# Second attention stage: POOL fetches the expert rows ahead of the query/key split, and the next batch's queries and keys are projected in slot 1 of the odd step and sent in that same step

## The chip, the cores and the metric

The kernel runs on one core of a Trainium2 chip. The metric is the device time of one execution in microseconds, from three executions of the kernel before (median 2278.39 us, lowest 2264.25, highest 2281.68). The engines are named as in the profile: PE (TensorE, matrix multiplications), DVE (VectorE), ACT (ScalarE), POOL (GpSimd) and SP (SyncE, which here issues nearly all DMAs). Each engine works through its own list of instructions in order and waits on semaphores.

## The reference, cut to what matters

Two transformer layers act on x of shape (16, 256, 128): each is a layer norm, an attention, and a mixture of experts that reads the same normed input; both results are added to x. The change lies in the second layer's attention, with relative positions:

```python
q, k, v = qkv[0] / sqrt(8), qkv[1], qkv[2]              # 16 heads of 8
score = einsum('bhqd,bhkd->bhqk', q, k) + einsum('bhqd,qkd->bhqk', q, pe_k)
attn  = softmax(score, axis=-1)                          # 256 x 256 for each head
ctx   = einsum('bhqk,bhkd->bhqd', attn, v) + einsum('bhqk,qkd->bhqd', attn, pe_v)
x = x + ctx @ W_out + b_out + experts_out                # experts_out: two gated rows for each token
```

`pe_k` and `pe_v` are tables of 129 rows, looked up by the clipped distance of key and query. The experts' outputs were computed earlier and lie in DRAM (`eo`); the attention stage fetches for each token the two rows that its gates name and adds them.

## The kernel before, in words

The stages run one after the other: first norm, first experts, first attention, second norm and gating, tables, second experts, and last the second attention (`attn1_stage`), which holds all edits.

That stage walks 32 **steps** s, two for each of the 16 batches: an even step (`it` = 0) handles the first 128 queries of a batch, an odd one (`it` = 1) the other 128. The first four steps are written out, the other 28 are a loop of four steps on each engine. A step has eight **slots** hp = 0 to 7, each for two heads. In a slot PE multiplies scores of its own step (`key_scores`, tile `a1ps_S`) and relative scores of the *next* step (`rel_scores`, `a1ps_R`), and transposes weights that are two slots old (`a1ps_T`). DVE adds the relative part and takes the maxima (`a1Pm`), ACT exponentiates, and copies the relative scores out (`a1Rt`). Between them PE does for the tile one step back the value products (`rel_values` in slots 2 to 5, `weigh` in 3 to 6, `folds` in 7), and for the tile two steps back the output product (`project_out`, L1273, slot 1), which waits for DVE's `divide` (`a1cT`, in slot 0).

The relative scores are skewed through DRAM by quarters of two slots: SP's `send_band` (L1528, `skew<-a1Rt`) waits for ACT, `fetch_band` (L1537, `a1Sb<-skew`) waits for the send. DVE needs a quarter of a step before its first slot.

Queries and keys of the batch after next come by a longer way. PE multiplies them (`project_qk`, L906, tile `a1ps_p`) in slot 6 of each odd step; ACT adds biases (`keep_qk`, L915 to L917, `a1qkf`); POOL splits each float into three bf16 parts (`split_qk`, five operations on lines L928 and L934, `a1prt` and `a1low`); SP writes them to DRAM (`send_parts`, L941, `parts<-a1prt`) at the end of its odd step; and in the following even step SP reads them back in the layout that the scores need (`stack`, L953 and L955, `a1stk<-parts`), in three fills of five DMAs: ahead of the sends of quarter 0, 1 and 2. PE waits for all fifteen before the first relative scores of the odd step after that.

Four more pieces take part. POOL's `copy_x` (L1491) copies the next input for the value projection. POOL's `gather(s - 2)` (L1496 to L1501) copies the row numbers of the tile two steps back and issues two indirect DMAs into `a1rows`; it waits until DVE has used the rows before. DVE's `combine(s - 2)` (L1428), the last thing in slot 7 of its step, waits for these rows and adds them to x. DVE's `keep_v` (L1383, slot 0 of odd steps) copies the projected values out of `a1ps_p`, which also holds every other one of the relative value products (`rel_values` with odd k).

The order on POOL in an odd step is: `copy_x`, `split_qk`, `gather`. In an even step there is only `gather`.

Of the kernel before, what the change touches and what calls it, by code (L numbers as in the profile page):

```python
# [63 lines left out]
def up(n):  # L64

    return max(n, 0) if isinstance(n, int) else n
# [813 lines left out]
STACK = 16 * PARTS * (2 + PARTS)  # L880
# [234 lines left out]
def attn1_stage(nc, front, x_all, xnT_all, a, gates, slot_ids, ident, one, bias_q, bias_k, bias_v, rel_st, tabs, pick, fold, ones_row):  # L1115
# [3 lines left out]
    skew, parts = a["skew"], a["parts"]  # L1119
# [3 lines left out]
    with Pool(nc) as m:  # L1123
# [59 lines left out]
        with nc.Block() as block:  # L1183
            @block.tensor
            def _(pe):
                def project_qk(n):

                    pe.wait_ge(sm["v_ready"], up(n - 1))
                    pe.wait_ge(sm["X_ready"], up((n - 2) * 8 + 4))
                    pe.wait_ge(sm["qk_ready"], n)  # L1190
                    multiply_qk(nc, front, ps_p, xnT_all, n)

# [34 lines left out]
                def rel_values(s, b, it, k):  # L1227

                    pe.wait_ge(sm["X_ready"], up(s * 4 + k - 1))
                    if k == 1:  # L1230

                        pe.wait_ge(sm["v_ready"], b + 1)
                        pe.wait_ge(sm["qk_ready"], b + (2 if it == 0 else 3))
                    if k == 0:
                        pe.wait_ge(sm["Ta_ready"], (s + 1) * 4)
                        pe.wait_ge(sm["Tv_ready"], (s + 1) * 4)
                    for n in range(2):
                        ig = 2 * k + n
                        use = [(t, jt) for t, (i2, jt, g2) in enumerate(TABLES) if (i2, g2) == (it, ig)]
                        for q, (t, jt) in enumerate(use):  # L1240
                            ins = nc.tensor.matmul(ps_X[k % 2][:, n, :, :], tabs[:, t, :], PT[it][:, jt, :, ig * GI:(ig + 1) * GI],  # L1241
                                                   start=(q == 0), stop=(q == len(use) - 1))
                    ins.then_inc(sm["X_done"], 1)
# [32 lines left out]
                def step(r, i):  # L1276
                    s = r * 4 + i
                    it, par = tile_of(i)
                    nit, npar = tile_of(i + 1)
                    pit = 1 - it  # L1280
                    behind = tiles_behind(r, i)
                    prev_b = r * 2 + par - (1 if it == 0 else 0)
                    for hp in range(HP):
                        key_scores(s, it, par, hp)
                        if it == 1 and hp == 0:
                            pe.wait_ge(stacked[npar], (r + 1 + (1 if i == 3 else 0)) * STACK)
                        rel_scores(s + 1, nit, npar, hp)
                        if hp >= LAG:
                            transposes(s, hp - LAG)
                        elif behind >= 1:  # L1290
                            transposes(s - 1, hp + HP - LAG)
                        if behind >= 2 and hp == 1:
                            project_out(s - 2)
                        if behind >= 1:
                            if hp == 2:
                                reciprocals(s - 1)
                            if 2 <= hp < 6:
                                rel_values(s - 1, prev_b, pit, hp - 2)
                            if 3 <= hp < 7:
                                weigh(s - 1, prev_b, pit, hp - 3)  # L1300
                            if hp == 7:
                                folds(s - 1)
                        if it == 1 and hp == 6:
                            project_qk(r * 2 + par + 2)
                        if it == 0 and hp == 7:
                            project_v(r * 2 + par)

# [16 lines left out]
            @block.scalar  # L1324
            def _(act):
                def keep_R(s, hp):
                    act.wait_ge(sm["R_done"], s * HP + hp + 1)
                    if hp % PQ == 0:

                        act.wait_ge(skew_in[hp // PQ], s * 16)  # L1330
                    nc.scalar.activation(Rt[:, hp, :, :], ps_R[:, :, :].rearrange("p n c -> p c n"), ACT.Copy).then_inc(sm["R_ready"], 1)  # L1331

                def exponentials(s, it, hp):
                    for h in (2 * hp, 2 * hp + 1):
                        act.wait_ge(sm["S_ready"], s * H1 + h + 1)
                        nc.scalar.activation(Pm[:, place(h), :], Pm[:, place(h), :], ACT.Exp, bias=nmx[it][:, h:h + 1], scale=-1.0,  # L1336
                                             accum_out=den[it][:, h:h + 1]).then_inc(sm["P_ready"], 1)

                def keep_rdT(s):
                    act.wait_ge(sm["rdT_done"], s + 1)  # L1340
                    act.wait_ge(sm["cT_ready"], s)
                    nc.scalar.activation(rdT[:, :], rdT_ps, ACT.Copy).then_inc(sm["rdT_ready"], 1)

                def keep_T(s, it, k):
                    act.wait_ge(sm["T_done"], s * HP + k + 1)
                    act.wait_ge(sm["c_done"], up(s - 1))
                    nc.scalar.activation(PT[it][:, :, 2 * k:2 * k + 2, :].rearrange("p j h i -> p h j i"), ps_T[k % 2][:, :, :, :],
                                         ACT.Copy).then_inc(sm["Ta_ready"], 1)

                def step(r, i):  # L1350
                    s = r * 4 + i
                    it, par = tile_of(i)
                    behind = tiles_behind(r, i)
                    for hp in range(HP):
                        keep_R(s + 1, hp)
                        exponentials(s, it, hp)
                        if hp % 2 == 0:
                            if hp >= LAG:
                                keep_T(s, it, hp - LAG)
                            elif behind >= 1:  # L1360
                                keep_T(s - 1, 1 - it, hp + HP - LAG)
                        if behind >= 1 and hp == 2:
                            keep_rdT(s - 1)
                        if it == 1 and hp == 6:
                            keep_qk(nc, act, front, ps_p, bias_q, bias_k, r * 2 + par + 2)

                for hp in range(HP):
                    keep_R(0, hp)
                steps(act, step)
                keep_T(last, 1, HP - LAG)  # L1370
                keep_rdT(last)
# [114 lines left out]
            @block.gpsimd  # L1486
            def _(pool):
                def copy_x(n):

                    pool.wait_ge(sm["v_done"], n)  # L1490
                    nc.gpsimd.tensor_copy(xb[:, :], xnT_all[:, bass.ds(n * T, T)]).then_inc(sm["xb_ready"], 1)  # L1491

                def gather(s):

                    pool.wait_ge(sm["combined"], s)
                    nc.gpsimd.tensor_copy(ids[:, :, :], slot_ids[:, :, bass.ds(s, 1)]).then_inc(sm["ids_ready"], 1)  # L1496
                    pool.wait_ge(sm["ids_ready"], s + 1)

                    nc.gpsimd.tensor_tensor(pool_taker[:, :], one[:, :], one[:, :], ALU.mult)
                    for k in range(2):  # L1500
                        nc.gpsimd.indirect_dma_start(  # L1501
                            out=rows[:, k, :], out_offset=None, in_=a["eo"],
                            in_offset=bass.IndirectOffsetOnAxis(ap=ids[:, k, :], axis=0)).then_inc(sm["rows_in"], 16)

                def step(r, i):
                    it, par = tile_of(i)
                    if it == 1:

                        copy_x(r * 2 + par + 1)
                        split_qk(nc.gpsimd, pool, front, one, r * 2 + par + 2, stacked[1 - par], (r + 1 + par) * STACK)  # L1510
                    if tiles_behind(r, i) >= 2:
                        gather(r * 4 + i - 2)

                pool.wait_ge(sm["loaded"], 16 * 4)
                pool.wait_ge(sm["cleared"], 1)
                copy_x(0)
                steps(pool, step)
                gather(last - 1)
                gather(last)

            @block.sync
            def _(sp):
# [18 lines left out]
                def step(r, i):  # L1541
# [14 lines left out]
                    fill(2)  # L1556
                    send_band(s + 1, nit, 2)
                    fetch_band(s + 1, nit, 1)
                    send_band(s + 1, nit, 3)
                    fetch_band(s + 1, nit, 2)  # L1560
                    if it == 1:
                        send_parts(sp, front, parts, r * 2 + par + 2)

                sp.wait_ge(stacked[0], STACK)
                send_parts(sp, front, parts, 1)
# [112 lines left out]
```

## Time and profile before

| what | value |
|---|---|
| median of three runs (lowest to highest) | 2278.39 us (2264.25 to 2281.68) |
| the profiled execution: its time, its span | 2281.45 us, 2279.8 us |
| mean granted TensorE clock, as a share of full | 0.884 |
| busy: PE, DVE, ACT, POOL | 1821.5, 887.0, 770.7, 441.4 us |
| the second attention stage | from about 1370 us to the end |
| distance between two projections (L915, first and last start 1409.6 and 2236.8 us, sixteen of them) | 55.15 us on average |

The profile is one execution. A row of the timeline gives an instruction's start, its duration, engine, line, operation, and what it writes and reads; a bracket behind it gives how long its engine stood idle just before and which event ended that. "issue" in such a bracket means that the trace shows no event that was waited for. DMA rows on SP are the time of issuing, not of the transfer. The windows give busy times in a stretch, the granted TensorE clock (1.00 is 2.4 GHz, 0.50 is 1.2 GHz), and the mean busy share of the 16 DMA engines.

### The profile page before, as it was taken

How to read it: one execution, taken by the hardware profiler on the slowest of the kernel's cores; microseconds unless marked ns; L12 is line 12 of the kernel's file. 1: busy time of each engine (PE TensorE's matmuls, PEld its weight loads, DVE VectorE, ACT ScalarE, POOL GpSimd, SP SyncE). 2: the span in 40 equal slices, each digit the busy share in tenths (PEclk: the TensorE clock that was granted, in tenths of full speed). 3: DMA queues.
4: the chain of work that ended last, by engine and by line, in shares of the span. 5: the costliest groups of instructions: out<-in, count | busy, mean ns of one | idle time of the engine just before them, and what ended most of it. 6: DMA issues, size and time to landing. Idle time of an engine off the chain costs nothing. (4 is left out here: it accounts for less than half of the span.)

```text
span 2279.8 us, 41554 instructions
## 1 busy us (share of the span) xinstructions
PE 1821.5 (80%) x13308; PEld 1360.8 (60%) x13308; DVE 887.0 (39%) x2802; ACT 770.7 (34%) x2089; POOL 441.4 (19%) x621
## 2 busy tenths in 40 slices
PE   3789999999999999515999977677777676767675
PEld 3567777777777777402555545455555555555553
DVE  3323333333333333461222225344444454445442
ACT  1331222222222222101222226454555455545551
POOL 1001111111111111156000001222222222222222
PEclk9898999999999999657999988787878788878887
DMA  1009200000000000033222226655555565556563
GB/s 51 33 0 65 48 0 0 0 0 0 0 0 0 0 0 0 1 102 118 89 83 83 83 73 185 182 162 159 165 156 169 153 174 164 164 157 174 161 166 102
DMA packets 249060, 195.00 MB, mean 86 GB/s; under 512 B 81395, under 2 KB 237902, under 8 KB 248901
## 3 DMA queue, kind: packets, MB, share of 16 engines
q1 hardware_dynamic: 240070, 179.07, 30.0%
q0 software_dynamic: 5376, 12.44, 1.9%
q10 hardware_dynamic: 3456, 1.57, 0.3%
q8 instruction: 76, 1.25, 0.2%
q14 instruction: 82, 0.67, 0.1%
HBM read 113.56 MB, written 79.31 MB: 85 GB/s over the span
## 5 line engine op out<-in xcount | busy, mean ns | idle before, releaser
L1336 ACT ACTIVATE a1Pm<-a1Pm,a1nmx 128x256 f32<-128x256 f32 x512 | 254.3, 501 | 190.2 <-DVE a1nmx L1398 190.2
L1398 DVE CUSTOM_DVE_ANT_0 a1Pm<-a1ps_S,a1Sb 128x256 f32<-128x256 f32 x512 | 195.9, 421 | 227.6 <-issue 223.0
L587 DVE TENSOR_TENSOR a0MT<-a0ps_M,mask 128x384 f32<-128x384 f32 x256 | 142.8, 558 | 313.4 <-PE a0ps_M L500 313.4
L551 ACT ACTIVATE a0qk<-a0ps_qk 128x512 f32<-128x512 f32 x128 | 76.5, 597 | 430.9 <-PE a0ps_qk L476 430.9
L1331 ACT ACTIVATE a1Rt<-a1ps_R 128x384 f32<-128x384 f32 x264 | 128.9, 488 | 228.7 <-PE a1ps_R L1205 216.0
L1224 PE MATMUL a1ps_T<-ident,a1Pm 128*128 128x128 f32 x1024 | 172.3, 295 | 0.2 <-ACT a1Pm L1336 0.2
L1273 PE MATMUL a1ps_c<-a1w_out,a1cT 128*128 128x128 f32 x64 | 18.9, 387 | 189.4 <-DVE a1cT L1413 189.4
L846 DVE TENSOR_TENSOR f1hid<-f1ge,f1ps_b 128x512 f32<-128x512 f32 x96 | 66.0, 687 | 263.6 <-PE f1ps_b L788 263.6
L584 DVE TENSOR_TENSOR a0AT<-a0ps_A,mask 128x384 f32<-128x384 f32 x256 | 130.9, 553 | 65.7 <-PE a0ps_A L485 65.7
L498 PE MATMUL a0ps_M<-a0AT 128*128 128x256 f32 x512 | 153.2, 381 | 0.0
L476 PE MATMUL a0ps_qk<-xnT_all,a0w_qk 128*128 (+1 forms) x512 | 145.1, 406 | 2.5 <-POOL a0w_qk L453 2.5
L453 POOL TENSOR_TENSOR a0w_v<-a0w_in,one 128x128 f32<-128x128 f32 x128 | 51.1, 399 | 435.0 <-PE a0ps_v L492 435.0
L1273 PEld LDWEIGHTS a1ps_c<-a1w_out,a1cT 128*128 128x128 f32 x64 | 12.9, 252 | 194.2 <-DVE a1cT L1413 194.2
L1224 PEld LDWEIGHTS a1ps_T<-ident,a1Pm 128*128 128x128 f32 x1024 | 126.6, 153 | 2.7 <-ACT a1Pm L1336 0.5
L1205 PE MATMUL a1ps_R<-rel_st,a1stk 72*128 72x192 bf16 x528 | 95.9, 267 | 40.1 <-ACT a1Rt L1331 17.1
L1214 PE MATMUL a1ps_S<-a1stk 72*128 72x256 bf16 x512 | 108.7, 297 | 19.5 <-issue 19.5
L1241 PE MATMUL a1ps_X<-a1PT,tabs 128*128 128x256 f32 x384 | 123.7, 472 | 0.0
L796 PE MATMUL f1ps_o<-f1wo,f1hid 128*128 128x128 f32 (+1 forms) x768 | 111.6, 291 | 5.1 <-DVE f1hid L846 5.1
L796 PEld LDWEIGHTS f1ps_o<-f1wo,f1hid 128*128 128x128 f32 (+1 forms) x768 | 95.1, 190 | 23.1 <-DVE f1hid L846 6.2
L499 PEld LDWEIGHTS a0ps_M<-a0AT 128*128 128x128 f32 x512 | 97.4, 190 | 13.2
L787 PE MATMUL f1ps_a<-f1xT,f1w 128*128 128x512 f32 x192 | 101.3, 609 | 0.7 <-ACT f1xT L813 0.7
L476 PEld LDWEIGHTS a0ps_qk<-xnT_all,a0w_qk 128*128 128x128 f32 x512 | 87.8, 191 | 23.3 <-issue 3.0
(248 smaller groups left out, 3461.7 us busy)
## 6 DMA issues: line engine op xcount, KB each, us to landing
skew<-a1Rt SPq DMA_DIRECT2D x132, 384.0 KB, 3.6
a1Sb<-skew SPq DMA_DIRECT2D x131, 384.0 KB, 4.1
a1stk<-parts SPq DMA_DIRECT2D x102, 192.0 KB
f1w<-in_L_ffn_w_kernel SPq DMA_DIRECT2D x32, 344.0 KB, 3.4
parts<-a1prt SPq DMA_DIRECT2D x18, 576.0 KB, 2.8
a1stk<-parts SPq DMA_DIRECT2D x153, 64.0 KB
f1wo<-in_L_ffn_wo_kernel SPq DMA_DIRECT2D x16, 320.0 KB, 4.3
slots<-zeros SPq DMA_DIRECT2D x8, 512.0 KB, 15.1
```

What stands on the lines that cost most here:

```text
L476: ins = nc.tensor.matmul(ps_qk[:, i, :], w_qk[:, i, :], xnT_all[:, bass.ds(b * T, T)], start=True, stop=True)
L498: nc.tensor.matmul(ps_M[h][:, 0:T], AT[h][:, 0:P], AT[h][:, 0:T], start=True, stop=True)
L584: nc.vector.tensor_tensor(AT[h][:, :], ps_A[h][:, 0:HB], mask[:, :], ALU.mult).then_inc(A_ready, 1)
L587: nc.vector.tensor_tensor(MT[h][:, :], ps_M[h][:, 0:HB], mask[:, :], ALU.mult).then_inc(M_ready, 1)
L787: nc.tensor.matmul(ps_a[u % 2][0:n, :], w0[i][:, u * P:u * P + n], xT[i][:, :], start=True, stop=True).then_inc(a_done, 1)
L796: ins = nc.tensor.matmul(ps_o[i][:, s, :], hid[0:n, c, s * P:(s + 1) * P], wo[i][0:n, c, :], start=(c == 0), stop=(c == HC - 1))
L1214: ins = nc.tensor.matmul(ps_S[hp % 2][:, n, :], stk[par][:, 0, h, it * P:(it + 1) * P], stk[par][:, 1 + it, h, :], start=True, stop=True)
L1224: ins = nc.tensor.transpose(ps_T[k % 2][:, n, jt, :], Pm[:, place(2 * k + n), jt * P:(jt + 1) * P], ident[:, :])
L1241: ins = nc.tensor.matmul(ps_X[k % 2][:, n, :, :], tabs[:, t, :], PT[it][:, jt, :, ig * GI:(ig + 1) * GI], start=(q == 0), stop=(q == len(u ...
L1331: nc.scalar.activation(Rt[:, hp, :, :], ps_R[:, :, :].rearrange("p n c -> p c n"), ACT.Copy).then_inc(sm["R_ready"], 1)
L1336: nc.scalar.activation(Pm[:, place(h), :], Pm[:, place(h), :], ACT.Exp, bias=nmx[it][:, h:h + 1], scale=-1.0, accum_out=den[it][:, h:h + 1 ...
L1398: nc.vector.tensor_tensor_reduce(out=Pm[:, place(h), :], in0=ps_S[hp % 2][:, n, :], in1=bias_of(it, hp, n), scale=-1.0, scalar=3.0e38, op0 ...
```

## The change

In each odd step:

- POOL does `gather` ahead of `split_qk` instead of behind it.
- PE does `project_qk` in slot 1, ahead of `project_out`, instead of in slot 6, and ACT does `keep_qk` in slot 1. The projection's wait for DVE's value picks is lowered to those of the batches before, since `a1ps_p` is not yet in use by this batch; the first odd product that follows (`rel_values` with k = 1) now waits for the copies of this projection.
- SP does `send_parts` ahead of the last quarter's `send_band` and `fetch_band` instead of behind them.

```diff
                 def project_qk(n):
                     pe.wait_ge(sm["v_ready"], up(n - 1))
-                    pe.wait_ge(sm["X_ready"], up((n - 2) * 8 + 4))
+                    pe.wait_ge(sm["X_ready"], up((n - 2) * 8))
...
                     if k == 1:
                         pe.wait_ge(sm["v_ready"], b + 1)
-                        pe.wait_ge(sm["qk_ready"], b + (2 if it == 0 else 3))
+                        pe.wait_ge(sm["qk_ready"], b + 3)
...
+                        if it == 1 and hp == 1:
+                            project_qk(r * 2 + par + 2)
                         if behind >= 2 and hp == 1:
                             project_out(s - 2)
...
-                        if it == 1 and hp == 6:
-                            project_qk(r * 2 + par + 2)
...
-                        if it == 1 and hp == 6:
+                        if it == 1 and hp == 1:
                             keep_qk(nc, act, front, ps_p, bias_q, bias_k, r * 2 + par + 2)
...
                         copy_x(r * 2 + par + 1)
-                        split_qk(nc.gpsimd, pool, front, one, r * 2 + par + 2, stacked[1 - par], (r + 1 + par) * STACK)
                     if tiles_behind(r, i) >= 2:
                         gather(r * 4 + i - 2)
+                    if it == 1:
+                        split_qk(nc.gpsimd, pool, front, one, r * 2 + par + 2, stacked[1 - par], (r + 1 + par) * STACK)
...
                     fetch_band(s + 1, nit, 1)
+                    if it == 1:
+                        send_parts(sp, front, parts, r * 2 + par + 2)
                     send_band(s + 1, nit, 3)
                     fetch_band(s + 1, nit, 2)
-                    if it == 1:
-                        send_parts(sp, front, parts, r * 2 + par + 2)
```

POOL, the fourth of the steps that are written out (odd; - is the kernel before, + the changed one): L1491 is the copy, L928 and L934 the split, L1496 to L1501 the fetching of the rows.

```order
 L1501 DMA a1rows<-eo,a1ids 128x128 x2
 L1491 COPY a1xb<-xnT_all 128x256
+L1496 COPY a1ids<-slot_ids 128x2
+L1499 TENSOR_TENSOR a1pool_taker<-one 128x1
+L1501 DMA a1rows<-eo,a1ids 128x128 x2
 L928 TENSOR_TENSOR a1prt<-a1qkf,one 128x768
 L934 TENSOR_TENSOR a1low<-a1qkf,a1prt 128x768
...
 L934 TENSOR_TENSOR a1low<-a1low,a1prt 128x768
 L928 TENSOR_TENSOR a1prt<-a1low,one 128x768
-L1496 COPY a1ids<-slot_ids 128x2
-L1499 TENSOR_TENSOR a1pool_taker<-one 128x1
-L1501 DMA a1rows<-eo,a1ids 128x128 x2
```

The two indirect DMAs and what leads to them move ahead of all five operations of the split.

PE, the same step: L906 is the projection, L1273 and L1274 the output product, L1253 `weigh`.

```order
 L1224 MATMUL a1ps_T<-ident,a1Pm 128x128 x4
+L906 MATMUL a1ps_p<-xnT_all,a1w_in 128x256 x2
 L1273 MATMUL a1ps_c<-a1w_out,a1cT 128x128
 L1274 MATMUL a1ps_c<-a1b_out,ones_row 128x128
...
 L1253 MATMUL a1ps_c<-a1PT,a1vx 32x128 x8
-L906 MATMUL a1ps_p<-xnT_all,a1w_in 128x256 x2
 L1214 MATMUL a1ps_S<-a1stk 128x256 x2
 L1205 MATMUL a1ps_R<-rel_st,a1stk 128x192 x2
```

The projection moves from behind slot 6's last product to ahead of the output product of slot 1.

SP, the last part of an odd step in the loop and the start of the even step after it, with what each DMA waits for; of before:

```order
L1537 DMA a1Sb<-skew 128x2x384 [waits a1skew_out1]
L1526 REGISTER_ALU
L1528 DMA skew<-a1Rt 128x2x384 [waits a1R_ready]
L1537 DMA a1Sb<-skew 128x2x384 [waits a1skew_out2]
L940 REGISTER_ALU
L941 DMA parts<-a1prt 128x2304 [waits a1split]
L946 REGISTER_ALU
L953 DMA a1stk<-parts 24x16x256 [waits a1parts_out]
```

and of the change (whose lines L1530 and L1539 are the L1528 and L1537 of before):

```order
L1539 DMA a1Sb<-skew 128x2x384 [waits a1skew_out1]
L940 REGISTER_ALU
L941 DMA parts<-a1prt 128x2304 [waits a1split]
L1528 REGISTER_ALU
L1530 DMA skew<-a1Rt 128x2x384 [waits a1R_ready]
L1539 DMA a1Sb<-skew 128x2x384 [waits a1skew_out2]
L946 REGISTER_ALU
L953 DMA a1stk<-parts 24x16x256 [waits a1parts_out]
```

The parts go out one quarter earlier, so a send and a fetch now stand behind their wait, and they no longer stand directly ahead of the first fill.

## Rows read from the trace of the kernel before

**Rows 1.** The waits of the whole span: in total us, times, longest us.

```profile
DVE x_all L1428 <- DMA a1rows<-eo,a1ids: 192.8, 16, 13.2
PE a1ps_c L1273 <- DVE a1cT L1413: 189.4, 16, 13.6
```

**Rows 2.** The timeline of POOL in one odd step (start, us, engine, line).

```profile
1995.85 0.39 POOL L1491 COPY a1xb<-xnT_all 128x256 f32 x1 [16.80 <-PE a1ps_p L1198]
2016.33 1.47 POOL L928 TENSOR_TENSOR a1prt<-a1qkf,one 128x768 bf16<-128x768 f32 x1 [20.09 <-ACT a1qkf L917]
...
2024.85 1.02 POOL L1501 DMA_INDIRECT a1rows<-eo,a1ids  x1
```

**Rows 3.** The timeline of DVE in the same odd step.

```profile
1996.98 1.14 DVE L1383 TENSOR_TENSOR a1vx<-a1ps_p,bias_v 128x64 f32<-128x64 f32 x8
...
2029.65 0.35 DVE L1428 SCALAR_TENSOR_TENSOR x_all<-a1rows,gates,x_all 128x128 f32 x1 [13.09 <-DMA a1rows<-eo,a1ids]
```

**Rows 4.** The timeline of PE: that odd step and the even step behind it.

```profile
1997.38 0.39 PE L1273 MATMUL a1ps_c<-a1w_out,a1cT 128*128 128x128 f32 x2
...
2000.18 0.30 PE L1269 MATMUL a1ps_c<-ident,a1rrep 128*128 128x128 f32 x1 [0.84 <-DVE x_all L1418]
...
2013.79 1.13 PE L906 MATMUL a1ps_p<-xnT_all,a1w_in 128*128 x4 [0.39 <-DVE a1X L1407]
...
2015.67 1.08 PE L1261 MATMUL a1ps_c<-a1X,fold 128*32 128x128 f32 x32
...
2035.56 0.80 PE L1273 MATMUL a1ps_c<-a1w_out,a1cT 128*128 128x128 f32 x2 [13.31 <-DVE a1cT L1413]
...
2041.94 0.38 PE L1214 MATMUL a1ps_S<-a1stk 72*128 72x256 bf16 x2
```

**Rows 5.** The timeline of PE: the same stretch of the stage's first unstalled even step.

```profile
1413.21 0.39 PE L1273 MATMUL a1ps_c<-a1w_out,a1cT 128*128 128x128 f32 x2
...
1417.20 0.38 PE L1214 MATMUL a1ps_S<-a1stk 72*128 72x256 bf16 x2
```

**Rows 6.** The timeline of PE: another odd step, from L1269 to the folds.

```profile
1836.73 0.30 PE L1269 MATMUL a1ps_c<-ident,a1rrep 128*128 128x128 f32 x1 [0.84 <-DVE x_all L1418]
...
1850.55 1.08 PE L1261 MATMUL a1ps_c<-a1X,fold 128*32 128x128 f32 x32
```

**Rows 7.** The timeline of PE: waits for DMAs, and for ACT, in the first three steps.

```profile
1392.35 0.50 PE L1205 MATMUL a1ps_R<-rel_st,a1stk 72*128 72x192 bf16 x2 [7.99 <-DMA a1stk<-parts]
...
1431.95 0.50 PE L1205 MATMUL a1ps_R<-rel_st,a1stk 72*128 72x192 bf16 x2 [4.89 <-ACT a1Rt L1331]
...
1441.07 0.50 PE L1205 MATMUL a1ps_R<-rel_st,a1stk 72*128 72x192 bf16 x2 [4.31 <-DMA a1stk<-parts]
```

**Rows 8.** The timeline of SP: the third step's first fill, then the odd step of rows 2.

```profile
1421.71 0.78 SPq L953 DMA_DIRECT2D a1stk<-parts  x2
...
2010.11 0.47 SPq L1537 DMA_DIRECT2D a1Sb<-skew  x1
...
2016.97 1.56 SPq L1537 DMA_DIRECT2D a1Sb<-skew  x1
2024.34 0.34 SPq L941 DMA_DIRECT2D parts<-a1prt  x1
```

**Rows 9.** Windows: us, PE, PEld, DVE, ACT, POOL busy (x count), clock, DMA share, GB/s.

```profile
1996.00:2051.00 55.00, 37.40 (x331) 28.27 (x333) 23.36 (x106) 25.87 (x84) 12.53 (x14) 0.78 0.55 151
2036.00:2041.00 5.00, 5.00 (x19) 3.97 (x19) 2.31 (x11) 4.04 (x14) 0.00 (x0) 0.50 0.61 178
1425.00:1428.00 3.00, 2.06 (x37) 1.23 (x26) 0.21 (x1) 0.00 (x0) 0.00 (x0) 1.00 0.97 262
```

**Rows 10.** Window and timeline of DVE while POOL splits, and the same copy later.

```profile
1410.89:1418.90 8.01, 5.46 (x27) 1.00 0.36 101
...
1413.76 0.40 DVE L1436 COPY a1rrep<-a1rden 128x128 f32<-128x128 f32 x1
...
2036.40 0.23 DVE L1436 COPY a1rrep<-a1rden 128x128 f32<-128x128 f32 x1
```

## The prediction

> **What bounds the kernel now.** I read the list of waits first, then the timelines of one odd step of the second attention on POOL, DVE, PE and SP, then windows. The reader is to see in the waits that DVE stood 192.8 us in 16 waits for the experts' rows, and PE 189.4 us in 16 waits for DVE's `a1cT` [rows 1]. They are one stall seen twice. In the odd step POOL copies at 1995.85, stands idle until the projection's copies come, splits from 2016.33, and issues the rows only at 2024.85 [rows 2]; DVE, at the end of slot 7, waits 13.09 us for them until 2029.65 [rows 3]; PE, two slots into the next step, waits 13.31 us until 2035.56 [rows 4]. So the rows wait behind a split that waits for slot 6. An even step has no split and no such wait. Spread over the 15 odd steps from the fourth step on, PE's total is 12.6 us each.
>
> Two things come with the stall. PE comes out of it slow: from the output product to the scores of slot 3 it takes 2041.94 - 2035.56 = 6.38 us [rows 4], and 1417.20 - 1413.21 = 3.99 us where no stall went before [rows 5]; the granted clock is 0.50 in the first stretch [rows 9] and 1.00 in the second [rows 10], after an idle PE and a busy one. And the parts leave late: SP sends them at 2024.34, over seven microseconds after its last fetch at 2016.97 [rows 8].
>
> **The change part by part**, against the profiled execution's 2281.45 us, which lies 3.06 above the median.
>
> *Rows ahead of the split.* POOL is free at the start of the odd step (its copy at 1995.85 [rows 2]) and the rows before were used at the end of the step before, so the issue moves from 29 us into the step to about 3 us, with slot 7 some 20 us in. From issue to use there were 4.8 us (2024.85 to 2029.65 [rows 2, 3]). The wait goes whole: **-189.4**. What is late next is PE itself: the junction from even to odd step has no wait for `a1cT`, and the odd-to-even one becomes like it.
>
> *PE's clock behind the stall.* 6.38 - 3.99 = 2.39 us in each of 15 even steps: **-35.9**. Bounds: none of it, if the clock stays low for another reason, to all.
>
> *The parts earlier.* In the first batches the fills came so late that PE waited 4.89 us for ACT (which stood behind late bands) and 4.31 for the fills themselves [rows 7]; the first fill was issued at 1421.71 [rows 8], ten microseconds into its even step. Both go: **-9.2**. The 7.99 us at 1392.35 belongs to parts made before this stage and stays.
>
> *Projection in slot 1.* It now waits for `keep_v`, which ends at 1996.98 + 1.14 = 1998.12 [rows 3], where PE would be at 1997.38 [rows 4]: 0.8 us with the semaphore. Queued behind it on PE are the output product, slot 2's scores and the reciprocals; the latter waited 0.84 us for DVE anyway [rows 4], and that is now covered, as is the 0.39 us before the old place. Its own 1.13 us [rows 4] only moves. 0.8 - 0.84 - 0.39 = -0.43, 16 times: **-6.9**. Without those covers it would cost 0.8 times 16 = 13. ACT's three copies move with it; the product that waits for them is two slots later.
>
> *Split and parts.* The split started 2.54 us after the projection did (2013.79 to 2016.33 [rows 4, 2]) and ended about 8 us later (SP's send at 2024.34 [rows 8]). With the projection at 1998.2 it runs from 2000.7 to 2008.7. SP reaches the send right behind its fetch at 2010.11 [rows 8]. So the send that now stands ahead of the last band waits for nothing; if the split were 4 us longer, that band would be held, and it has half a step until its use. Cost 0, covered by that distance.
>
> The split now runs while DVE is at work. In the first batch it did so already: DVE was busy for 5.46 of the 8.01 us, and one copy of it took 0.40 us there instead of 0.23 [rows 10]; no other row of DVE in that window is longer than its like elsewhere. So I price it at 0.17 us off the path: 0. The Trainium skill (GPSIMD Engine Reference, "Key points") says that GpSimd shares its SBUF interfaces with VectorE and contends with instructions in a two-port mode or with two SBUF inputs. That rule speaks against the change, since by it part of DVE's work would stand still during the split; the one stretched copy agrees with it, the operations that read PSUM do not show it.
>
> *DMA in the even step.* This is the uncertain term. Before, the first fill and its issue fell into the stall; now all three fills and the bands share the even step. In the third step, where everything was issued in a row, it took from 1421.71 [rows 8] to 1441.07 [rows 7], 19.4 us, until PE had its fills, with the DMA engines 0.97 busy [rows 9]. Now the first fill comes about 0.5 us after the step's start (SP's last fetch at 2016.97, PE's folds over at 2016.75 [rows 8, 4]), so the fills would be in 19.9 us after it. PE needs them about 18 us after it, an estimate from odd steps: 2000.18 - 1995.85 - 0.84 = 3.5 us to L1269 [rows 4, 2], 14.90 - 1.13 - 0.39 = 13.4 to the folds' end without the projection [rows 6, 4], and about 1 us of value projection and first scores. So up to 2 us late. The same room is taken when PE's clock dips: an odd step took 2015.67 + 1.08 - 2000.18 = 16.57 us from L1269 to the folds' end [rows 4] and another 1850.55 + 1.08 - 1836.73 = 14.90 [rows 6]; even steps may get the same 1.67 us. The two overlap: I take 1.8 us for each of 15 even steps, **+27**. Bounds: 0, and the 9.2 us of the first batch, 138 in all. I stay near the low end because the first fill is ten microseconds earlier than there; the mean load bears it: 0.55 of 55 us [rows 9] is 30 us of DMA for two steps of some 41.
>
> *Loop turns.* PE's idle time at the turns of its loop is not part of the waits for `a1cT` and stays as it is: 0.
>
> Sum: 2281.45 - 189.4 - 35.9 - 9.2 - 6.9 + 27 = **2067**; less the 3 to the median, about **2065 us**.
>
> **The rivals.**
>
> *DMA becomes the bound* (chance 0.12): each even step loses what the first batch lost, 9.2 us. Then neither the 9.2 of gain nor PE's clock comes, so 2281.45 - 189.4 - 6.9 + 138 = 2223, or 2187 if the clock does rise. For it: 0.97 busy. Against: in the even steps after that no wait of PE for a fill is in the list.
>
> *POOL and DVE exclude each other* (0.05): DVE's 5.46 us [rows 10] wait in each odd step, 15 times 82, 2067 + 82 = 2149. Against: the unchanged operations just named. It is the rule cited above taken in full.
>
> *Slower than before* (0.03): in every even step the bands and fills queue as at the stage's start, with all three waits of rows 7, 17.2 us, 258 in 15; 2281.45 - 189.4 - 6.9 + 258 = 2343. It decides from a loss of (189.4 + 6.9) / 15 = 13.1 us per even step on. For it: the transfers of two steps then have a fourth less time. Against: the 30 us of load in 41.
>
> *The rows don't come earlier* (0.03): `gather` is itself held by a wait that the trace hides, behind the copy, say. Then only the split's moving counts, and with it a shorter stall comes later: within 1% of 2278. Against: POOL's copy ran right at the step's start.
>
> *More than forecast* (0.07): fills fully hidden and no dips, 2040, or 2037 at the median.
>
> Forecast: 0.70.
>
> **How the numbers follow.** Likeliest 2065. Low end: 2037, less 12 because runs of before lie down to 2264: 2025. High end: 5 us lost in each even step in place of 1.8, 48 more, and half of the clock's gain, 18 more, gives 2131; I take 2140. Outside are then the exclusion, the slower case and the one without gain, 0.11, and some three quarters of the DMA rival, 0.09: 0.20 together. Faster by over 1% (about what a measurement of this kernel tells from no change): 0.70 + 0.12 + 0.05 + 0.07 = 0.94; within 1%: 0.03; slower: 0.03.
>
> **What would show it.** Right: DVE's wait for the rows gone from the list; PE's longest waits no longer for `a1cT`; the distance of two projections 41 to 42 us in place of 55; `a1qkf` written some 5 us into the odd step, and SP's parts right behind its third fetch; X products at the full clock in even steps. Wrong: PE waiting for `a1stk` or ACT for `a1Sb` in even steps (DMA); long DVE rows beside the split (exclusion); a wait of PE for `a1vx` far above 0.8 us at L906, with the rows behind it late.

## The result and the profile after

The changed kernel takes 2074.75 us (median of nine runs, 2068.72 to 2078.43). The kernel before, run beside it on the same chips, takes 2276.48 us (ten runs, 2264.25 to 2281.68). The ratio is 0.9116, with a 95% interval of 0.9098 to 0.9135. The forecast was 2065 us, ten microseconds less. The profiled execution of the changed kernel took 2070.52 us, against 2281.45 before: 210.9 us less.

The page of the changed kernel: span, busy times, DMA share in 40 slices (in tenths), and the main DMA queue.

```profile
span 2068.9 us, 41547 instructions
...
PE 1781.5 (86%) x13308; PEld 1343.2 (65%) x13308; DVE 888.5 (43%) x2802; ACT 767.1 (37%) x2089; POOL 441.8 (21%) x621
...
DMA  1108600000000000000442222167877778777885
...
q1 hardware_dynamic: 240070, 179.07, 34.0%
```

PE runs the same 13308 matrix multiplications as before, in 1781.5 us instead of 1821.5: 40.0 us less at a higher clock (granted 0.924 of full on average, 0.884 before). The other 170.9 us were time in which PE stood still. In the last 14 slices, which are the changed stage, the DMA engines are 0.7 to 0.8 busy but in the first and the last one.

The waits of the changed kernel (engine, instruction, what it waited for: total us, times, longest us), to be held against [rows 1]:

```profile
PE a1ps_R L1205 <- DMA a1stk<-parts: 45.2, 10, 7.6
PE a1ps_S L1214 <- issue: 25.3, 6, 4.5
...
DVE a1taker L1395 <- DMA a1Sb<-skew: 18.7, 8, 9.1
...
PE a1ps_p L906 <- DVE a1vx L1383: 4.4, 6, 0.7
PE a1ps_c L1269 <- DVE x_all L1418: 0.5, 1, 0.5
PE a1ps_c L1273 <- DVE a1cT L1413: 0.4, 1, 0.4
```

and of the kernel before, for the fills:

```profile
PE a1ps_R L1205 <- DMA a1stk<-parts: 12.3, 2, 8.0
```

PE's 189.4 us for `a1cT` are 0.4. The largest that is left to PE in this stage is the wait for the fills, `a1stk`: 45.2 us, 12.3 before. The second is PE's idle time at the turns of its loop (L1214, "issue"), 25.3 us in six turns, 19.5 before.

POOL in one odd step of the changed kernel, against [rows 2]:

```profile
1896.62 0.39 POOL L1491 COPY a1xb<-xnT_all 128x256 f32 x1 [21.59 <-PE a1ps_p L1198]
...
1897.56 1.00 POOL L1501 DMA_INDIRECT a1rows<-eo,a1ids  x1
...
1901.66 1.47 POOL L928 TENSOR_TENSOR a1prt<-a1qkf,one 128x768 bf16<-128x768 f32 x1 [1.84 <-ACT a1qkf L917]
```

PE in the same step, and SP (whose first row is the first fill of an even step three steps earlier), against [rows 4, 8]:

```profile
1899.05 1.12 PE L906 MATMUL a1ps_p<-xnT_all,a1w_in 128*128 x4 [0.73 <-DVE a1vx L1383]
1900.01 0.38 PE L1273 MATMUL a1ps_c<-a1w_out,a1cT 128*128 128x128 f32 x2
```

```profile
1830.00 0.97 SPq L953 DMA_DIRECT2D a1stk<-parts  x2
...
1909.66 0.47 SPq L1539 DMA_DIRECT2D a1Sb<-skew  x1
1910.25 0.42 SPq L941 DMA_DIRECT2D parts<-a1prt  x1
```

The rows are issued a microsecond into the step, 17 us ahead of their use; the split starts five microseconds into the step; the parts leave right behind the third fetch, with no wait. All three go as the prediction described.

What is late now is the fill. PE from one even step's start through the odd step to the next even step's start:

```profile
1828.36 1.08 PE L1261 MATMUL a1ps_c<-a1X,fold 128*32 128x128 f32 x32
...
1851.98 0.50 PE L1205 MATMUL a1ps_R<-rel_st,a1stk 72*128 72x192 bf16 x2 [4.55 <-DMA a1stk<-parts]
...
1857.92 0.27 PE L1269 MATMUL a1ps_c<-ident,a1rrep 128*128 128x128 f32 x1
...
1870.15 1.08 PE L1261 MATMUL a1ps_c<-a1X,fold 128*32 128x128 f32 x32
...
1875.41 0.60 PE L1214 MATMUL a1ps_S<-a1stk 72*128 72x256 bf16 x2 [4.18 <-issue]
```

Windows of the changed kernel: us, busy us of PE, PEld, DVE, ACT, POOL (x count), clock, DMA share, GB/s.

```profile
1826.00:1852.00 26.00, 21.32 (x260) 16.29 (x261) 17.72 (x82) 16.88 (x56) 5.01 (x9) 0.95 0.93 235
1811.00:1852.00 41.00, 35.59 (x390) 27.38 (x388) 27.93 (x130) 28.24 (x93) 15.37 (x19) 0.97 0.83 220
...
1875.40:1880.00 4.60, 4.59 (x21) 3.81 (x22) 2.90 (x14) 3.31 (x11) 0.00 (x0) 0.50 0.81 176
1852.00:1857.00 5.00, 5.00 (x22) 4.28 (x22) 1.82 (x8) 3.75 (x13) 0.00 (x0) 0.57 0.76 251
```

The even step begins with the folds' end at 1829.44, and PE wants the fills 18.0 us later (1851.98 - 4.55 = 1847.43), as forecast. They come 22.5 us after the step's start, not 19.9, with the DMA engines 0.93 busy. The loop turns every four steps, at the start of an even step: there PE stands for 4.18 us, from the folds' end at 1871.23 to 1875.41, and at the end of that step it finds its fills there. The nine waits for fills after the first batch's old one (7.6) are 2.8 to 6.0 us long, and all are at the ends of even steps without a turn. Behind either pause the clock falls: from 0.97 over the two steps ahead to 0.50 (the level of 1.2 GHz) behind the turn and 0.57 behind the fill.

### The profile page after: what moved, and what is told of

Its sections match the earlier page's. It is cut to its first block and busy times, and to the rows that moved or that the text cites. A ratio compares the mean times of both kernels' runs of the same rounds, so it can differ in the third digit from the quotient of the medians.

```text
span 2068.9 us, 41547 instructions
## 1 busy us (share of the span) xinstructions
PE 1781.5 (86%) x13308; PEld 1343.2 (65%) x13308; DVE 888.5 (43%) x2802; ACT 767.1 (37%) x2089; POOL 441.8 (21%) x621
## 5 line engine op out<-in xcount | busy, mean ns | idle before, releaser
L1398 DVE CUSTOM_DVE_ANT_0 a1Pm<-a1ps_S,a1Sb 128x256 f32<-128x256 f32 x512 | 196.1, 421 | 161.2 <-issue 156.7
L1205 PE MATMUL a1ps_R<-rel_st,a1stk 72*128 72x192 bf16 x528 | 96.9, 269 | 66.5 <-DMA a1stk<-parts 45.2
L1214 PE MATMUL a1ps_S<-a1stk 72*128 72x256 bf16 x512 | 108.4, 296 | 25.3 <-issue 25.3
L1205 PEld LDWEIGHTS a1ps_R<-rel_st,a1stk 72*128 72x128 bf16 x528 | 51.4, 105 | 89.7 <-issue 45.9
L1241 PE MATMUL a1ps_X<-a1PT,tabs 128*128 128x256 f32 x384 | 101.4, 404 | 0.0
L484 PE MATMUL a0ps_A<-a0qk 64*128 64x256 f32 x512 | 91.3, 430 | 11.0 <-ACT a0qk L551 11.0
```

The source lines that it names most:

```text
L1205: ins = nc.tensor.matmul(ps_R[:, n, :], stk[par][:, 0, 2 * hp + n, it * P:(it + 1) * P], rel_st[:, it, :], start=True, stop=True)
L1214: ins = nc.tensor.matmul(ps_S[hp % 2][:, n, :], stk[par][:, 0, h, it * P:(it + 1) * P], stk[par][:, 1 + it, h, :], start=True, stop=True)
L1398: nc.vector.tensor_tensor_reduce(out=Pm[:, place(h), :], in0=ps_S[hp % 2][:, n, :], in1=bias_of(it, hp, n), scale=-1.0, scalar=3.0e38, op0 ...
```

## The experiments

The change has three parts: **gather** (POOL's order), **project** (projection in slot 1, with its waits) and **send** (parts ahead of the last band). The first four runs leave parts out. The kernel before took 2282.96 us beside them, 6.5 us more than beside the changed kernel, so differences between such groups of runs are good to a few microseconds.

**The gather alone.** Edit: only the hunk of POOL.

```diff
+                    if tiles_behind(r, i) >= 2:
+                        gather(r * 4 + i - 2)
                     if it == 1:
                         split_qk(...)
-                    if tiles_behind(r, i) >= 2:
-                        gather(r * 4 + i - 2)
```

> Only the order on POOL is changed (rows ahead of the split); projection in slot 6 and the parts sent at the end of the odd step, as before. Theory A (what pays is that parts and rows both leave early, and the projection's slot sets that): the wait for the rows goes, but the split ends some 8 us into the even step, the first fill is issued some 11 us into it and the fills land 19.4 us later, 12 us after PE wants them, as in the stage's first batch, whose two projections stand 49 us apart. So about 49 us for two steps against 42.7 with the whole change: 2075 + 15 x 6.3 = 2170 us (2140 to 2200). Theory B (the order on POOL is what pays, the rest is small): 2075 to 2100 us.

Measured: 2225.94 us, ratio 0.977 (0.9729 to 0.981). Both theories missed; A's 2170 is nearer. The order on POOL alone gives 57 us, not the 189 that the prediction put on it. Its waits, of the page's view and of SP:

```profile
PE a1ps_R L1205 <- DMA a1stk<-parts: 90.4, 16, 7.4
DVE a1taker L1395 <- DMA a1Sb<-skew: 66.2, 25, 9.0
...
ACT a1Rt L1331 <- DMA a1Sb<-skew: 38.9, 12, 7.4
...
SPq L941 <- POOL a1prt L928: 100.9, 16, 6.8
```

The rows are in time, but the split is as late as ever. SP stands 6.3 us on average in each odd step for it, its bands and fills come late behind that, and PE, ACT and DVE wait for those. A second loss was in neither theory: the split falls beside other work of DVE, and stretches it (last section).

**Projection and send, without the gather.** Edit: the change without the hunk of POOL.

> The other two parts without the order on POOL: projection in slot 1, parts sent ahead of the last band, but the rows fetched behind the split. Theory A: the split is over about 13.5 us into the odd step, the rows are issued by 16 us and land by 19 us, slot 7 wants them at about 20 us: no wait, 2075 us (2068 to 2090), so that the order on POOL adds nothing to the rest. Theory B: DVE waits for the rows again, several us in each odd step, over 2120 us.

Measured: 2075.87 us, 0.9108 (0.9073 to 0.9143): the whole gain. A hit.

```profile
PE a1ps_R L1205 <- DMA a1stk<-parts: 31.7, 11, 7.7
...
DVE x_all L1428 <- DMA a1rows<-eo,a1ids: 24.4, 14, 3.1
```

With the split over some 13 us into the step (in the changed kernel), rows that are issued behind it are at most 3.1 us late, and PE's waits for fills shrink by 13.5 us. So the gather's new place is worth nothing beside the other two parts. It does spare PE a wait, but another takes its time: PE stands 13.8 us for `a1cT` and 31.7 for the fills here, 0.4 and 45.2 in the changed kernel, 45.5 and 45.6 together.

**Without the send.** Edit: `send_parts` back behind the last `fetch_band`.

> Order on POOL and projection as in the change, but the parts sent at the end of SP's odd step as before. Theory A with DMA as the limit of the even step: the first fill must wait for the parts to land, 2.5 to 5 us after the step's start, so the fills come 3 to 4 us later in each even step and PE's wait for them grows by that: 2075 + 15 x 3.5 = about 2125 us (2100 to 2140). Rival: the place of the send costs nothing since the fills have room: 2075 us.

Measured: 2122.98 us, 0.9311 (0.9264 to 0.9357): A hit. The send's place is worth 48 us (47 against the kernel without the gather, which ran beside it): the first fill then stands directly behind the send and SP waits 66.9 us in 15 for it to land, which makes PE wait for each fill.

```profile
PE a1ps_R L1205 <- DMA a1stk<-parts: 79.5, 16, 7.9
```

**Without the projection.** Edit: `project_qk` and `keep_qk` back in slot 6.

> Order on POOL and send ahead of the last band, but projection in slot 6. Theory A: SP stands at the send until the split is over, some 8 us into the even step, with the last band's send and fetch behind it; DVE wants that band 9 us into the step, gets it about 17 us in; fills as late as without the early send. So slower than the order on POOL alone by 3 to 8 us per even step: 2215 to 2290 us. Rival (the send's place is harmless): as with the order on POOL alone.

Measured: 2260.24 us, 0.9897 (0.9855 to 0.9939). It is inside A's range, but by luck: that range stood on the 2170 us for the gather alone, which came out 56 higher. Against the gather alone it is 34 us slower, 2.3 in each of 15 even steps and not 3 to 8. The direction is A's: SP now reaches the send early and is held by a split that is still late, with the last band behind it.

```profile
SPq L941 <- POOL a1prt L928: 218.7, 16, 13.8
```

From this kernel to the changed one the projection's place is worth 185 us. It is the part that the others need. The projection's move by itself was not run.

The next four look at the fills that PE now waits for (the kernel before: 2275.96 us).

**A short third fill.** Edit, from the second batch on (shortened; the queries' rows are cut likewise):

```diff
-    sp.dma_start(stk[par][rows, w, :, :], k_rows[:, w, :, :])
+    sp.dma_start(stk[par][rows, w, 0:heads, :], k_rows[:, w, 0:heads, :])    # heads = 1 of 16 in fill 2
```

> The changed kernel with its third fill cut to one head of sixteen from the second batch on (five DMAs still, a sixteenth of the bytes), so that part of the scores is computed from old keys and queries. It asks whether the lateness of the fills is what is left. Theory A (the DMA work of the even step sets when PE goes on): PE's waits for the fills, 37.6 us in the changed kernel's steady steps, go, and with them the slow clock behind each: 2075 - 37.6 - about 10 = 2027 us (2020 to 2040). Rival B (another wait stands right behind, for the bands or for ACT): over 2060 us.

Measured: 2022.68 us, 0.8897 (0.8864 to 0.893): A hit; fewer bytes give 52 us. The page and the waits of this kernel:

```profile
PE 1761.9 (87%) x13308; PEld 1323.9 (66%) x13308; DVE 887.4 (44%) x2802; ACT 764.2 (38%) x2089; POOL 442.0 (22%) x621
...
PE a1ps_R L1205 <- DMA a1stk<-parts: 15.0, 9, 7.4
```

Of the 50.4 us between the two profiled executions, 30.2 are PE's waits for fills (45.2 to 15.0) and 19.6 the same matrix multiplications at a higher clock (1781.5 to 1761.9).

**The third fill earlier.** Edit: `fill(2)` moved up behind `fill(1)`, ahead of a band's send and fetch.

> The changed kernel with the third fill issued right behind the second, ahead of the second quarter's send and fetch. Theory A, if what is late is the issue of the third fill (12 us into the step, with five DMAs that take SP 4.6 us): it lands some 3 to 4 us earlier and PE's waits for fills nearly go, 2040 us (2030 to 2058). Rival B, if the DMA engines are full over the whole even step: the bands behind it come later by as much, and DVE or ACT waits for them instead, 2065 to 2085 us.

Measured: 2092.15 us, 0.9185 (0.9149 to 0.9222), slower than the change and outside both expectations.

```profile
ACT a1Rt L1331 <- DMA a1Sb<-skew: 51.4, 12, 6.5
DVE a1taker L1395 <- DMA a1Sb<-skew: 36.7, 8, 9.1
...
PE a1ps_R L1205 <- DMA a1stk<-parts: 24.3, 10, 6.2
```

The wait for fills falls by 21 us; DVE's for bands rises by 18, and ACT's from 6.6 to 51.4. This order only chooses which of the transfers are late.

**Fewer turns.** Edit (shortened): the loop of each engine holds eight steps, and eight are written out ahead of it.

```diff
-            with eng.Fori(1, B // 2) as r:
-                for i in range(4): step(r, i)
+            with eng.Fori(1, B // 4) as rr:
+                for u in range(2):
+                    for i in range(4): step(rr * 2 + u, i)
```

> The changed kernel with eight steps in a turn of the loop instead of four (eight steps written out, then three turns of eight): six turns inside the stage become two. PE stands 25.3 us at the six turns and runs at the lower clock behind them. If a turn is plain loss: 4 x (4.2 + 2.4) = 26 us less, 2049 us. If the fills set the pace: the even steps with a turn are those whose fills come in time, so where the turn goes a wait for the fills of some 4 us comes instead: 2062 to 2072 us.

Measured: 2078.06 us, 0.9139 (0.9106 to 0.9171): no gain, and above both expectations. Of six turns two are left (L1214's 25.3 us become 7.1), and the wait for fills takes their place (L1207 here is the L1205 of the changed kernel):

```profile
PE a1ps_R L1207 <- DMA a1stk<-parts: 68.6, 14, 7.1
```

**Both edits.**

> Both of the two before: third fill right behind the second, and eight steps in a turn. If the fill's order frees the even step, the turns become plain loss and the gains add: about 2040 - 20 = 2020 us (2005 to 2040). If the DMA engines are full, 2055 to 2075 us.

Measured: 2094.48 us, 0.9218 (0.9179 to 0.9257), outside both expectations and equal to the earlier fill alone. ACT and DVE wait for bands again (66.3 and 49.0 us).

The last three (the kernel before: 2276.82 us) ask whether larger pieces relieve the DMA engines.

**Parts laid out as the fills read them.** Edit (shortened): DRAM tile and sends; the fills read accordingly.

```diff
-    aps["parts"] = nc.dram_tensor("parts", (P, PARTS, 3, T), ...)
+    aps["parts"] = nc.dram_tensor("parts", (HD, PARTS, 3, H1, T), ...)
-    sp.dma_start(parts, front.prt[:, :, :, :])
+    for d in range(HD):
+        sp.dma_start(parts[d].rearrange("k w h t -> h k w t"), front.prt[d:P:HD, :, :, :])
```

> The changed kernel with the parts laid out in DRAM as the fills read them: the send writes eight transfers of pieces of 512 B, and each fill row is one piece of 8 KB on both sides instead of sixteen of 512 B. Same bytes, same results. Theory A (the DMA work of the even step sets the pace, and short pieces are what makes the fills dear: 512 B in 36 ns on average, 8192 B in 309 ns at the least): the fills take 2 to 4 us of DMA time less in each even step and PE's waits for them shrink as in the run with the short third fill: 2040 us (2015 to 2058). Rival B (8 KB pieces at their mean of about 500 ns, or eight sends that hold back the last band): 2060 to 2100 us.

Measured: 2104.96 us, 0.9249 (0.9206 to 0.9293): A missed, and it is slower still than B's 2060 to 2100. The page's queue and issues, and the waits:

```profile
q1 hardware_dynamic: 205438, 179.08, 33.4%
...
skew<-a1Rt SPq DMA_DIRECT2D x132, 384.0 KB, 5.6
...
PE a1ps_R L1206 <- DMA a1stk<-parts: 70.8, 15, 7.4
```

14% fewer packets carry the same bytes, yet take the engines hardly less time (33.4% of a span that is longer, against 34.0%), and a band's send lands in 5.6 us in place of 4.0. A's price was wrong: in the trace of this run a packet of 8192 B takes 560 ns on average (3672 of them), where A had counted on 309, the least. All packets of 512, 4608 and 8192 B together take 3369 us over the 16 engines, 3513 in the changed kernel: 0.6 us less of an engine's time for each batch, not 2 to 4. That larger pieces brought little is thus shown; why the kernel became 30 us slower is open, as eight sends in place of one, and where the pieces lie in DRAM, were changed together with their size.

**Short fill and fewer turns; new layout and fewer turns.**

> The short third fill (one head of sixteen from the second batch on, so part of the scores is old) together with eight steps in a turn of the loop. With eight steps alone nothing was won, since waits for the fills took the place of the turns. Theory A: where the fills no longer bind, the four turns left out are plain loss: 2023 - 20 = 2003 us (1993 to 2012). Rival B (something else than the fills takes up the time of a turn): 2018 to 2028 us.

> The new layout of the parts together with eight steps in a turn. Theory A: if the layout frees the even step, the turns become loss and the two add: about 15 us below the layout alone, 2025 us (2000 to 2045). Rival B: the layout frees too little and the turns' time goes to the fills again: equal to the layout alone.

Measured: 2019.92 us, 0.888 (0.8848 to 0.8912), and 2102.0 us, 0.9241 (0.9207 to 0.9274). Each is its like without the edit of the loop, as B said. Even with the short fill, PE's waits for fills rise again (15.0 to 29.6 us) when turns go. Of the kernels that move all the bytes, none is faster than the changed one.

## Why the prediction came out near, point by point

The time and the direction came as forecast; of the steps, some missed by more than the sum shows, and that they cancel is luck.

| step | forecast, us | measured, us | from |
|---|---|---|---|
| rows' wait | -189.4 | -189.0 | PE for `a1cT`, 189.4 to 0.4 |
| PE's clock | -35.9 | -40.0 | PE busy, 1821.5 to 1781.5 |
| parts earlier | -9.2 | -5.5 | PE for ACT, 17.1 to 11.6; the 4.31 for the fill is in the next but one |
| projection in slot 1 | -6.9 | -13.6 | PE at L906 and L1269, 18.5 to 4.9 |
| DMA in the even step | +27 | +32.9 | PE for fills, 12.3 to 45.2 |
| loop turns | 0 | +5.8 | L1214, 19.5 to 25.3 |
| sum | -214 | -209.4 of -210.9 | |

**The cause of the first term was wrong.** Its size is right, but the prediction put it on the gather's new place. Alone that place gave 57 us, and the change without it lost nothing. Two things in the odd step hung on the late split: the rows behind it on POOL, and the parts behind it on SP. The gather mends the first, and the parts are then late enough to hold PE by way of the fills. The projection in slot 1 mends both. The term "parts earlier" was sized by the waits of the first batches, 9.2 us, as if the parts were in time elsewhere; in the profile of before their lateness was hidden under the stall. From the gather alone to the whole change it is 2225.94 - 2074.75 = 151 us, of which the parts have a share. Of the 144.7 us between the two profiled executions, PE's waits for the fills are 45.2 (90.4 to 45.2), those for ACT 15.7 (27.3 to 11.6), those for `a1cT` 17.2 (17.6 to 0.4; last section), and 64.0 are the same matrix multiplications at a higher clock (1845.5 to 1781.5). The sum came out because all parts were made.

**The clock was under-priced, and the DMA too.** PE's X products (L1241 into `a1ps_X`), the ones behind the stall, fell from 472 to 404 ns on average. With the short fill PE's busy time as a whole fell to 1761.9, 59.6 below before. So even steps with fewer late fills would have given back more than the 2.39 us each that two rows showed, and the pauses behind late fills take about 20 of it again. The price of the DMA is then 30.2 + 19.6 = 50 us by that run, not 27, and at least that, since some waits for fills are left in it: inside the bounds of 0 and 138, but nearly twice the value taken. The two misses cancel.

**The shape of the DMA term was wrong.** Forecast was 1.8 us in every even step, for late fills and clock dips together. Measured are waits of 2.8 to 6.0 us in the even steps without a turn, that is in every second one once the loop runs, and none in the others. PE waiting for `a1stk` in even steps was one of the prediction's own signs of being wrong; the rival with the DMA as the bound came true in part, with 37.6 us of waits in nine steps and not 9.2 in each of 15. From the first fill's issue to PE's start it took 1851.98 - 1830.00 = 22.0 us where the first batch took 19.4. The prediction read that batch as full, by the 0.97 of three microseconds [rows 9]; over the 19.4 us the DMA engines were 0.90 busy and moved 217 GB/s, 4.2 MB, and over the 22.0 us now 0.96 and 230 GB/s, 5.1 MB. The bands and fills of two steps now come in 41 us: their load is 0.83 of that, 34.0 us, not the 30 forecast. The odd step from L1269 to the folds' end took 1871.23 - 1857.92 = 13.31 us, as estimated (13.4).

**The loop turns did not stay as they were.** One takes 4.2 us on average in place of 3.3; why is open. The run with two turns left shows that a turn is not paid on top of the fills but instead of them.

**Right.** The projection's wait for `a1vx` is 0.73 us (forecast 0.8), but it comes in 6 of 16 odd steps only, as in the others PE comes later; hence the larger gain. The send stands right behind the third fetch. Two projections are 42.6 us apart on average ((2027.3 - 1388.2) / 15, from the first and last start of L915) against the 41 to 42 named.

**The split beside DVE cost 0, for a reason that the prediction did not give.** Two kinds of DVE's rows do suffer beside POOL's split (last section); they were not there. In the changed kernel, the groups of DVE's lines (count, total us, mean ns, idle before):

```profile
L1428 DVE SCALAR_TENSOR_TENSOR x_all<-a1rows,gates,x_all 128x128 f32 (+1 forms) x64 | 22.2, 347 | 6.0 <-DVE x_all L1428 2.9 <-DMA a1rows<-eo,a1ids 1.7
...
L1436 DVE COPY a1rrep<-a1rden 128x128 f32<-128x128 f32 x32 | 7.5, 233 | 1.1
```

The split now lies in slots 2 to 5, L1428 in slot 7, and L1436 mostly before the split begins. That no operation that reads PSUM is stretched was read rightly from the first batch. The price of 0.17 us was an accident of the one copy in [rows 10]: it started at 1413.76 and ended at 1414.16, 0.07 us after POOL's L934, which had started at 1412.44 and took 1.65 us. So it was held as the rows of the last section are, but only for the end of that instruction.

## What to carry to other kernels

When two consumers hang on one late producer, removing the wait that shows only bares the other: price each from where its data are made, and not by the waits of a stage in which the longer one covers it. A term that is worth a whole stall belongs to the edit without which it stays, so ask of each edit what is left when it alone is made. Here, where the transfers of two steps fill 0.8 of their time, an earlier third fill, larger pieces and fewer turns brought nothing, and fewer bytes did. The order of the queue still counted where it made SP stand: the place of the send was worth 48 us.

## What the runs showed of the hardware

**POOL's split holds DVE up in two kinds of instruction.** In the kernel with the gather alone, the split lies at the end of the step. POOL:

```profile
1924.36 1.47 POOL L928 TENSOR_TENSOR a1prt<-a1qkf,one 128x768 bf16<-128x768 f32 x1 [20.14 <-ACT a1qkf L917]
1925.91 1.64 POOL L934 TENSOR_TENSOR a1low<-a1qkf,a1prt 128x768 f32<-128x768 f32 x1
...
1929.17 1.65 POOL L934 TENSOR_TENSOR a1low<-a1low,a1prt 128x768 f32<-128x768 f32 x1
```

DVE at the same time:

```profile
1924.43 1.54 DVE L1428 SCALAR_TENSOR_TENSOR x_all<-a1rows,gates,x_all 128x128 f32 x1
1926.12 1.57 DVE L1428 SCALAR_TENSOR_TENSOR x_all<-a1rows,gates,x_all 128x128 f32 x1 [0.15 <-DVE x_all L1428]
1927.62 0.41 DVE L1398 CUSTOM_DVE_ANT_0 a1Pm<-a1ps_S,a1Sb 128x256 f32<-128x256 f32 x1
...
1929.49 1.41 DVE L1436 COPY a1rrep<-a1rden 128x128 f32<-128x128 f32 x1
1930.82 0.68 DVE L1441 COPY a1PT<-a1ps_T 128x512 f32<-128x512 f32 x1
```

Each of the three long rows starts while POOL is in an instruction and ends 0.08 to 0.14 us after that instruction does (1925.97 to 1925.83, 1927.69 to 1927.55, 1930.90 to 1930.82), instead of after its own 0.35 or 0.23 us. The scores L1398, which have one input in PSUM, and the copy out of PSUM L1441 keep their 0.41 and 0.68 us. POOL's rows keep their length. PE, two slots into the next step:

```profile
1928.64 0.49 PE L1273 MATMUL a1ps_c<-a1w_out,a1cT 128*128 128x128 f32 x2 [1.84 <-DVE a1cT L1413]
```

In the span, the same two groups of DVE's lines in this kernel:

```profile
L1428 DVE SCALAR_TENSOR_TENSOR x_all<-a1rows,gates,x_all 128x128 f32 (+1 forms) x64 | 57.9, 904 | 6.1 <-DVE x_all L1428 2.9 <-DMA a1rows<-eo,a1ids 1.7
...
L1436 DVE COPY a1rrep<-a1rden 128x128 f32<-128x128 f32 x32 | 22.2, 695 | 1.1
```

That is 50.4 us more of DVE than in the changed kernel, and the kernel without the projection's move has the same 57.9 and 22.5. Part of it lies on the path: PE's waits for `a1cT`, which DVE writes behind these rows, are 17.6 us in 11 in this kernel and 17.5 in 13 in the one without the projection's move. They are 0.4 in the kernel without the send, where DVE waits 52.1 us for bands but no row of L1428 is longer than 0.353 us. Behind the wait shown the granted clock is 0.55 (1928.60 to 1935.70), against 1.00 ahead of it (1911 to 1924). What this slow clock adds over the whole stage, and so how much of the 56 us by which the gather alone came above theory A goes to the longer rows, was not isolated. The Trainium skill (SBUF — State Buffer, "SBUF: two separate sides") calls the port pair that DVE and GpSimd share an exclusive lock, held for a whole instruction by whichever starts first, and names DVE instructions in a two-port mode or with two SBUF inputs. These rows agree with it. So the exclusion that the prediction held as a rival is real, but for those two kinds of instruction, and it costs what the place of the split makes of it.
